# Eight weight chunks instead of two have their rounded part subtracted by GpSimd

### Which function is being tuned?

```python
x = L0_attn_x                                                  # 4 x 512 x 256, float32
x = x + 0.5 * _L0_ffn_ref(_layernorm(x), gate_w, Wg, Wu, Wd)   # 32 experts, top 8, inner width 96
x = x + _L0_attn_ref(_layernorm(x), Wq, Wk, Wv, Wproj)         # 16 heads, 4 KV heads, causal, rope
x = x + 0.5 * _L0_ffn_ref(_layernorm(x), gate_w, Wg, Wu, Wd)
# _L0_ffn_ref, for every token t and expert e:
g = einsum('th,eih->eti', x, Wg); u = einsum('th,eih->eti', x, Wu)
expert_out = einsum('eti,ehi->eth', silu(g) * u, Wd)
out = einsum('te,eth->th', routing_matrix, expert_out)
```

### Which lines change?

The list of the chunks whose subtraction GpSimd does has eight entries in place of two. GpSimd's subtraction of chunk 0 (a part of it) and all other instructions stay. The second edit gives the semaphore value by the place in the list, since the chunks no longer follow each other without gaps.

```diff
-BY_POOL = (1, 2)
+BY_POOL = (1, 2, 7, 10, 13, 16, 19, 22)
 SPLIT_LO = [s for s in ORDER if s[0] == "split lo" and s[1] not in BY_POOL]
...
         def is_split(p):
-            return (split_rest, 1 + p) if p in BY_POOL else (split_lo, SPLIT_LO.index(("split lo", p)) + 1)
+            return (split_rest, 2 + BY_POOL.index(p)) if p in BY_POOL else (split_lo, SPLIT_LO.index(("split lo", p)) + 1)
```

### What does the profiler show before the change?

The page is one execution under the profiler, slowest core; times in us unless marked ns, Lnnn a source line. Parts: engine busy times, 40 slices in busy tenths (PEclk is TensorE's granted clock), DMA queues, the critical chain, the costliest instruction groups (busy, mean ns, idle before and its releaser), DMA issues.

```text
span 249.6 us, 3708 instructions; the slowest of 8 cores (247.2 to 249.6 us)
## 1 busy us (share of the span) xinstructions
PE 224.5 (90%) x1283; PEld 190.6 (76%) x1283; DVE 166.8 (67%) x408; ACT 111.9 (45%) x229; POOL 64.2 (26%) x67
## 2 busy tenths in 40 slices
PE   5299799999999999597989899989799897999995
PEld 1299699999999999486657678856467566888884
DVE  2535877888995575778987765678995675553541
ACT  2417564445653434036488723240578932312210
POOL 7514424433333331322002202222101102032320
PEclk9999799999999999979999999999999997999999
DMA  6999980000000000000010010000000000000000
GB/s 152 277 294 344 332 284 22 1 3 0 3 0 0 3 0 1 0 3 0 0 42 5 0 42 3 1 0 0 1 3 0 0 0 0 4 0 24 0 0 21
DMA packets 5330, 11.64 MB, mean 47 GB/s; under 512 B 704, under 2 KB 1984, under 8 KB 5312
## 3 DMA queue, kind: packets, MB, share of 16 engines
q1 hardware_dynamic: 4880, 11.14, 14.2%
q10 hardware_dynamic: 432, 0.26, 0.6%
HBM read 11.14 MB, written 0.26 MB: 46 GB/s over the span
## 4 chain that ended last, share of the span: by engine, by line
PE 69%; DVE 15%; issue 5%; DMA 3%; POOL 3%; ACT 3%; DVEq 1%; POOLq 1%; SPq 0%; ACTq 0%
PE g_ps L410 4%; PE g_ps L412 4%; PE g_ps L411 4%; DMA w_in<-in_w 3%; PE acc L476 3%; PE acc L478 3%; PE acc L477 3%; DVE prob_lo L736 3%; PE acc L428 3%; PE g_ps L398 3%; PE acc L430 2%; PE acc L429 2%; PE g_ps L400 2%; PE u_ps L398 2%; PE u_ps L399 2%
## 5 line engine op out<-in xcount | busy, mean ns | idle before, releaser
L961 POOL TENSOR_TENSOR hid<-hid,R 128x512 f32<-128x512 f32 x18 | 24.2, 1344 | 104.5 <-DVE hid L767 97.8
L953 POOL TENSOR_TENSOR hid<-hid,spread 128x384 f32<-128x384 f32 x24 | 25.1, 1048 | 48.5 <-DVE hid L752 46.6
L752 DVE SCALAR_TENSOR_TENSOR hid<-hid,g_ps 128x384 f32<-128x384 f32 x24 | 13.2, 551 | 16.4 <-ACT hid L627 16.1
L410 PE MATMUL g_ps<-xt_hi,w_hi 128*128 128x384 f32 (+1 forms) x52 | 18.7, 359 | 4.6 <-DVE xt_lo L736 2.8
L613 ACT ACTIVATE w_hi<-w_in 128x768 fp32r<-128x768 f32 x24 | 19.7, 838 | 6.1 <-DMA w_in<-in_w 6.1
L736 DVE TENSOR_TENSOR w_lo<-w_in,w_hi 128x768 fp32r<-128x768 f32 (+1 forms) x22 | 21.4, 993 | 1.2 <-ACT w_hi L613 1.2
L736 DVE TENSOR_TENSOR prob_lo<-prob,prob_hi 128x512 fp32r<-128x512 f32 x24 | 18.6, 789 | 4.1 <-ACT prob L720 4.1
L428 PE MATMUL acc<-w_hi,h_hi 128*128 128x256 f32 x72 | 21.1, 294 | 0.0
L767 DVE SCALAR_TENSOR_TENSOR hid<-hid,g_ps 128x512 f32<-128x512 f32 x18 | 12.4, 686 | 12.6 <-ACT hid L640 12.6
L613 ACT ACTIVATE h_hi<-t_ps 128x512 fp32r<-128x512 f32 (+1 forms) x26 | 14.7, 566 | 13.4 <-PE t_ps L391 8.7
L640 ACT ACTIVATE hid<-g_ps 128x512 f32<-128x512 f32 x18 | 10.7, 597 | 22.1 <-PE g_ps L400 21.7
(11 more groups left out here) (192 smaller groups left out, 621.6 us busy)
## 6 DMA issues: line engine op xcount, KB each, us to landing
w_in<-in_w SPq DMA_DIRECT2D x24, 384.0 KB, 13.8
X<-in_x SPq DMA_DIRECT2D x3, 128.0 KB, 4.2
qkv_in<-in_qkv SPq DMA_DIRECT2D x1, 384.0 KB, 15.2
qkv_in<-in_proj SPq DMA_DIRECT2D x1, 256.0 KB, 3.2
mask<-in_mask SPq DMA_DIRECT2D x1, 256.0 KB, 2.9
out_y<-X SPq DMA_DIRECT2D x2, 128.0 KB, 1.9
X<-in_x ACTq DMA_DIRECT2D x1, 128.0 KB, 2.8
mask<-in_mask SPq DMA_DIRECT2D x1, 128.0 KB, 14.3
```

The lines of the kernel that those rows point to most:

```text
L410: nc.tensor.matmul(dst, hi, xt_hi[:, c, cols], start=(c == 0), stop=False)
L953: tt(h, h, spread, ALU.mult).then_inc(weighted, 1)
```

### How long did it take before?

| what | value |
|---|---|
| median time of 3 runs | 252.32 us (251.61 to 252.41) |
| the profiled execution's own time | 251.36 us |
| its span, slowest core (core 3) | 249.6 us |
| spans of the 8 cores | 247.2 to 249.6 us |
| TensorE matmuls busy | 224.5 us, 90% |
| VectorE busy | 166.8 us, 67% |
| ScalarE busy | 111.9 us, 45% |
| GpSimd busy | 64.2 us, 26% |
| TensorE, VectorE, GpSimd busy from 50 to 60 us | 10.00, 8.45, 3.07 us |
| TensorE, VectorE, GpSimd busy from 80 to 90 us | 10.00, 6.65, 3.51 us |
| VectorE's subtractions `w_lo<-w_in,w_hi` of 768 columns | 21, mean 1020 ns |
| GpSimd's subtractions `w_lo<-w_in,w_hi` of 768 columns | 2, mean 1836 ns |
| GpSimd's multiplications `hid<-hid,spread` | 24, mean 1048 ns |

### Faster or slower?

The kernel needs nearly the same time, 0.35% more.

The kernel with the change takes 252.69 us (median of 20 runs), the kernel before, run beside it, 251.55 us (20 runs). The ratio is 1.0035, with a 95% interval of 1.0018 to 1.0051: slower by 0.35%, or about 0.9 us. Ratios, their intervals and means over cores are worked out from the undisturbed runs alone (one run with the change, of 269.3 us, had four cores at a lower granted clock), so they are not the quotients of the medians beside them. The profiled execution took 252.13 us, with a span of 250.3 us on its slowest core (core 2).

The account below looks back on a forecast made before the run. The prediction took TensorE to set the pace in the first expert layer, 30 to 90 us. Minus 0.2 us for waits and plus 0.3 us for collisions net about zero, giving 252.3 us, range 251.2 to 253.7 us.

Parts of the forecast that it names:

- the likeliest case: Whole kernel: time within 0.3% of the kernel before, chance 0.56; slower by over 0.3% had 0.27, faster 0.17.
- TensorE sets the pace between 30 and 90 us: First expert layer, 24 weight chunks: TensorE busy all 10.00 us from 60 to 70 us, not waiting for VectorE.
- One GpSimd subtraction fits in each gap and is in time: GpSimd's gaps of about 2.1 us between weighting steps: each holds a 1.85 us subtraction; chunk 10 has 0.4 us to spare.
- VectorE gets 5.8 us back: VectorE, first expert layer: six subtractions of about 0.97 us leave it, freeing about 5.8 us.
- The sum: First expert layer: minus 0.2 us and plus 0.3 us, net about zero.
- The minus: First expert layer: TensorE's small waits on VectorE, a few tenths of a microsecond, may go, minus 0.2 us.
- The plus: First expert layer: a collision or two between GpSimd and VectorE may add plus 0.3 us.
- The strongest way to the slower side: Three or four of six chunks: VectorE waits behind GpSimd's 1.85 us subtraction, gating late, TensorE stands 0.3 to 0.5 us.
- The collision that the prediction looked at: Before the change: GpSimd's weighting took 1.67 us, normally 1.02, when a VectorE subtraction had started 0.16 us before it.

### Why was the prediction wrong?

The change made the kernel 0.35% slower (0.18% to 0.51%), where no difference was forecast as the likeliest case. The measured 252.69 us lies near the forecast time of 252.3 us and in the range, but that is luck: the forecast started from a time before of 252.3 us, the median of three runs, while the median of 20 runs is 251.55 us. The difference was forecast as about zero, and it was about 0.9 us.

**The main cause.** Two delays, each on all eight cores and each undone by itself, make 0.60 us, or 0.24%. The first is 0.24 us, between GpSimd's multiplications for chunks 10 and 12: GpSimd's subtraction of chunk 13 starts 0.07 us ahead of VectorE's of chunk 12 and holds it up until it is done, so that VectorE's takes 2.60 us instead of about 0.9, the gating behind it is late, and TensorE begins chunk 12 late. With chunk 13 alone moved to GpSimd the stretch grew from 7.27 to 7.50 us, and with the five others moved and not this one it was 7.26. The second is 0.36 us, between GpSimd's multiplications for units 3 and 4, two pieces of the expert layer that run among the steps of the attention: with six fewer instructions in VectorE's program, a stand of 0.40 us, in which VectorE issues nothing though no engine's work and no semaphore holds it up, falls between a drain and the copy of the attention output, on the path that TensorE waits for. Six empty instructions put into VectorE's idle time ahead of it took the stretch from 10.80 back to 10.45 us; the kernel before with its VectorE program made six instructions shorter, and GpSimd untouched, had 10.80 us as well. With both repaired and five of the six chunks still on GpSimd the ratio to the kernel before was 0.999 (0.9966 to 1.0013). The mean span of all cores was 0.8 us longer with the change (249.43 after 248.62 us) and the same as before with both repaired (248.60 us). The 0.2 us beyond 0.60 go with TensorE's clock: in the runs with the change 33% of the cores had a mean granted clock of at most 0.952 of full speed, in those of the kernel before 15%, with VectorE's program alone made shorter 36%, with both repaired 14%; and in the kernel before such cores took 1.8 us longer than the others. That a delay brings more time at the lower clock (1.2 in place of 2.4 GHz) is read from these shares and was not tested by itself.

**TensorE sets the pace between 30 and 90 us.** Right but for one chunk. The last ten chunks take 31.59 us in both kernels, and VectorE's freed time becomes idle time. At chunk 12 TensorE waited for VectorE's gating. Its busy time doesn't show it, as it reads 10.00 us of the stretch from 50 to 60 us in both kernels on core 2; the weight loads fell from 9.96 to 9.79 us there.

**One GpSimd subtraction fits in each gap and is in time.** Right for the chunks themselves, even where GpSimd had to let VectorE pass and took 2.58 us. Chunk 10 was ready at 50.85 us, and TensorE took it at 51.66 us. The narrowest was chunk 22, ready at 90.14 us and taken at 90.38 us, with 0.24 us to spare where about 0.4 us was forecast.

**VectorE gets 5.8 us back.** It got 3.3 us. With five chunks moved and not chunk 13, its busy time fell by 4.2 us (means of the cores), or 0.85 us for each in place of 0.97, as instructions in a row overlap a little; and the subtraction of chunk 12 gave more than 1.6 us away.

**The sum: minus 0.2 us for waits of TensorE that may go, plus 0.3 us for a collision or two.** This is the step that failed. The minus was an allowance with no row behind it, and of the stretches that the clock doesn't touch none stayed shorter. The plus was near in size and not in kind: it allowed for a collision or two, five of the six chunks collided, and one of the collisions cost TensorE 0.24 us and the others nothing. And a term was missing altogether: the change in the length of VectorE's program, 0.36 us, 80 us behind the changed code. The prediction looked for costs only where the changed instructions run.

**The strongest way to the slower side** was a VectorE subtraction that waits behind a whole GpSimd subtraction and makes the gating late. That is exactly what happened at chunk 12, but at one chunk and with 0.24 us, not at three or four with 0.3 to 0.5 us. (The 253.8 us that it was to give lay 0.1 us above the forecast's own range.) The reason can be read from the timelines. At chunks 7, 16, 19 and 22 VectorE's subtraction starts about 0.2 us ahead of GpSimd's and goes first, and it was GpSimd that waited, with its chunk still in time. At chunk 13 the order turned on 0.07 us. In the trace of before, core 3, GpSimd's multiplication ahead of it ended at 55.25 us, and VectorE's subtraction began at 55.28 us, so it could be seen that the order there was open. The collision that the prediction looked at, GpSimd's multiplication of 1.02 us that took 1.67 us beside a subtraction of VectorE, was the same effect with GpSimd as the one that stands.

The Trainium skill (SBUF — State Buffer, "Who interferes with whom") says that a VectorE instruction with two SBUF inputs contends with a GpSimd instruction that reads SBUF, and that the one that issues first makes the other block fully. The traces agree: VectorE's 2.60 us are what was left of GpSimd's 1.85 us, 1.78 us, and about 0.8 us of its own, while VectorE's steps with a PSUM operand kept their 0.55 us beside a GpSimd subtraction.

The second stand sits in front of VectorE's 316th instruction in each of the three kernels that show it, also when the program was one instruction longer than in the change, and with that number went a transfer of 8 KB on an instruction queue (at 134 us before, at 140 us after). The Trainium skill (Runtime: NRT & Kernel Launch, "Instruction fetch mechanics") says that each engine's instructions are fetched in blocks while it runs, that going over the end of a block costs a bump of the DMA queue, and that this is mostly hidden. Here it was not hidden when the path went through it. By that page, the stand is the end of a block: the runs show that it is fixed to a number in VectorE's program and lasts 0.40 us, 0.36 us of them lost on the path; that fetching is its mechanism is inferred from the transfer and the page.

### What carries over to other kernels?

Here moving work to an engine that had room gained nothing, as neither of the two was what TensorE waited for, and it lost by the order of two instructions. Look for pairs on VectorE and GpSimd that read only SBUF, and see which starts first and who waits behind the loser. A change of a few instructions also shifts all that follows in that engine's program. When a stretch that the change doesn't touch differs by some tenths of a microsecond on every core, look in the chain of waits for "issue" time between two instructions of the same engine, and test it with empty instructions put into idle time. For differences of a few tenths of a per cent, stretches between unchanged instructions, taken on all cores, tell what the time of the slowest core can't, and so does the mean span of all cores over the runs.

### What did the runs show of the hardware?

- VectorE stands 0.40 us at a place fixed by the number of the instruction (the 316th here), and idle time ahead of it doesn't hide it when a wait comes first: with one instruction more it sat behind the wait, and the stretch from GpSimd's multiplication for unit 3 to that for unit 4 was 10.89 us rather than 10.44. GpSimd showed a stand of 0.42 us ahead of a multiplication when its program was one instruction longer; the stretch around it grew by 0.33 us, of which 0.25 us was regained in the units behind. This one was seen in one kernel only and not tested by itself.
- A VectorE subtraction with a semaphore increment of two cost one instruction more than one with an increment of one, as its wait became an instruction of its own: 3708 instructions in the span against 3702, with six such subtractions.
- Two subtractions with all operands in SBUF, started 0.07 us apart on VectorE and GpSimd, took 2.60 us and 1.85 us; started the other way round, with VectorE 0.2 us ahead, GpSimd's took 2.58 us and VectorE's 1.07 us, no more than the same instruction took in the kernel before.
